# A feed-forward pass beside the output product, and evictions that stay in PSUM

### What is the reference?

```python
def attn(x):                                   # x: 2 x 8192 x 1024
    xn = (x - mu) / sqrt(var + 1e-5) * ln_g + ln_b
    x_proj, z = split(xn @ W_in.T + b_in)      # W_in: 2048 x 1024
    z = silu(z)
    B_proj = x_proj @ W_B.T * dt.mean()        # 16 states
    x_mean = causal_conv(B_proj, mean of the states' decays)
    y = (x_mean @ W_C.T + D_skip * x_proj) * z
    return y @ W_out.T + b_out + x
def ffn(x):                                    # weights ternary, activations 8 bit
    h = act_quant(x) @ weight_quant(w1).T      # 4096 x 1024
    h = silu(depthwise_conv1d(h, 3 taps) + conv_b)
    return act_quant(h) @ weight_quant(w2).T   # 1024 x 4096
x = x + layernorm(attn(layernorm(x)))
x = x + layernorm(ffn(layernorm(x)))
```

### What does the change do?

The x half of W_in is split and multiplied as a whole (40 items of 410 columns, the same groups as the z half) before any of W_out's tiles. W_out's weights are split beside the items. Its 17 tiles then run alone on TensorE, except that a first feed-forward pass of 384 tokens runs beside tiles 7 to 13, with its scale and quantisation beside tiles 14 to 17. Four more passes of 512, 512, 384 and 256 tokens follow. VectorE scales a block in place in PSUM, and the taps read PSUM; there is no b_ev buffer in SBUF any more. The maximum is taken for every block, not for every second. The square roots and reciprocals of the norms are powers of -0.5 by GpSimd, which also scales W2 for its ternary form. The buffers are laid out anew.

```diff
+NPASS = 5
+TILES = [3, 4, 4, 3, 2]
+FIRST = [0, 3, 7, 11, 14]
+COLS = [128 * n for n in TILES]
+SLOT_G = {t: list(range(5 * (t - 7), min(5 * (t - 7) + 5, 32))) for t in range(7, 14)}
+SLOT_K = 14
+SLOT_H = {15: 0, 16: 1, 17: 2}
...
-            e.dma_start(out=wr_of(j), in_=d_wout[:, (j - 8) * D:(j - 7) * D] if j < 16 else d_win[j - 16]
+            e.dma_start(out=wr_of(j), in_=d_win[j - 8] if j < 16 else d_wout[:, (j - 16) * D:(j - 15) * D]
                         ).then_inc(*WR2LD[wr_slot(j)].dma(j))
...
+    def win_col(p, g):
+        if p == 0:
+            return (4, 7, 5)[g % 3] * 512
+        return ((p * 33 + g + 1) % 2) * 1024 + shift(p)
...
-        for q in range(KD):
+        for q in range(NITEM):
             t_item(e, q)
...
         for t in range(NT):
-            u, h = unit_of(t), tile_rows(t)
-            for q in items_of(t):
-                t_item(e, q)
...
+            gs = SLOT_G.get(t, [])
+            t_wout(e, t, 0)
+            for g in gs[:3]:
+                t_ffn1_tile(e, 0, g)
+            if t == SLOT_K:
+                t_kred(e, 0)
+            t_wout(e, t, 1)
+            for g in gs[3:]:
+                t_ffn1_tile(e, 0, g)
...
-    def t_ffn1(e, w):
-            if mh == 0 and w:
-                e.wait_ge(*K_A.at("kbc", w - 1))
-            elif mh == 1:
-                e.wait_ge(*F_A.at("rbc", w))
-            elif mh > 1:
-                e.wait_ge(*F_V.at("ev", w, mh - 2))
...
+    def t_ffn1_tile(e, p, g):
+        n = COLS[p] + 2
...
+        elif g == 1:
+            e.wait_ge(*F_A.at("rbc", p))
+        else:
+            e.wait_ge(*F_V.at("conv", p, g - 2))
+        parts = ((0, 257), (257, 257)) if shift(p) else ((0, n),)
+        for k in range(KD):
+            for c, m in parts:
+                e.matmul(win(p, g, c, m), w1s_of(k, g) if p == 0 else w1_of(k, g), sb_xq.ap()[:, k * WX + c:k * WX + c + m],
+                         start=k == 0, stop=k == KD - 1).then_inc(*F_T.up("mm", p, g))
...
-                e.tensor_tensor(ev_of(w, g), psum[:, b * 512 + 255:b * 512 + 255 + WX], sb_rbc.ap(), op=ALU.mult
-                                ).then_inc(*F_V.up("ev", w, g))
...
+    def v_ev(e, p, g):
+        e.wait_ge(*F_T.at("mm", p, g))
+        if g == 0:
+            e.wait_ge(*F_A.at("rbc", p))
+        w = win(p, g)
+        e.tensor_tensor(w, w, sb_rbc.ap()[:, 0:COLS[p] + 2], op=ALU.mult).then_inc(*F_V.up("ev", p, g))
+
+    def v_conv(e, p, g):
+        hs, n = hs_of(p, g), COLS[p]
+        e.wait_ge(*F_A.at("tap0", p, g))
+        e.scalar_tensor_tensor(hs, win(p, g, 1, n), cwb[:, g * 3 + 1:g * 3 + 2], hs,
+                               op0=ALU.mult, op1=ALU.add).then_inc(*F_V.up())
+        e.wait_ge(*F_V.last())
+        e.scalar_tensor_tensor(hs, win(p, g, 2, n), cwb[:, g * 3 + 2:g * 3 + 3], hs,
+                               op0=ALU.mult, op1=ALU.add).then_inc(*F_V.up("conv", p, g))
...
+    def v_ffn1(e, p):
+        for g in range(KH + 1):
...
+                v_ev(e, p, g)
...
+            if g > 3:
+                v_max(e, p, g - 3)
+            if g:
+                v_conv(e, p, g - 1)
...
+    def g_ln(e, t):
+        h = tile_rows(t)
+        for f, which, key in ((RS4, 0, "m0"), (KK, 1, "m1")):
+            e.wait_ge(*LN_V.at(key, t))
+            e.tensor_scalar(sc(f, t)[0:h, :], mv(which, t)[0:h, 1:2], EPS, None, op0=ALU.add).then_inc(*LN_G.up())
+            e.wait_ge(*LN_G.last())
+            e.tensor_tensor(sc(f, t)[0:h, :], sc(f, t)[0:h, :], sb_cst.ap()[0:h, 1:2], op=ALU.pow
+                            ).then_inc(*LN_G.up("rs" if which == 0 else "kk", t))
```

More of the change, by code:

```diff
@@ L232, in write_program @@
     sb_xms = at("b_xms", [80, TLOC], BF16, TLOC * 2)
+    gz_low = (raw_at + 4096 + 31) // 32 * 32
+    assert gz_low + 2 * 1664 <= keep
+    place[0] = zone4
+    sb_y = at("b_y", [128, 3 * TC], F32, 3 * TC * 4)
+    gst = (TC * 4 + 31) // 32 * 32
+    gz_at = [gz_low, gz_low + gst] + [place[0] + i * gst for i in range(4)]
+    place[0] = zone4 + 12288
+    assert gz_at[-1] + TC * 4 <= place[0]
+    sb_wca = at("b_wca", [128, 1024], F32, 4096)
+    sb_wcb = at("b_wcb", [128, 1024], F32, 4096)
@@ new lines, in write_program @@
+    sb_wq8 = at("b_wq8", [128, 2 * 1024], F8, 2 * 1024)
+    gz_at.append(place[0])
+    NGZ = len(gz_at)
+    sb_gz = [over(f"b_gz{i}", [128, TC], F32, a) for i, a in enumerate(gz_at)]
+    assert gz_at[-1] + TC * 4 <= top
+    sb_wxh = over("b_wxh", [128, KD * D], BF16, zone_a)
+    sb_wxl = over("b_wxl", [128, KD * D], BF16, zone_a + 16384)
+    sb_woh = over("b_woh", [128, KD * D], BF16, zone_b)
+    sb_wol = over("b_wol", [128, KD * D], BF16, zone_b + 16384)
+    place[0] = base
+    sb_rbc = at("b_rbc", [128, 520], F32, 520 * 4)
@@ L272, in write_program @@
[L272 to L277, removed]
+    assert place[0] <= zone4 + 12288
+    sb_ha = over("b_ha", [128, 16 * 512], F32, zone_a)
+    sb_hx = over("b_hx", [128, 16 * XR // 2], F32, keep)
+    sb_w1s = over("b_w1s", [128, 16 * 2048], F8, zone_a)
+    sb_w1q = over("b_w1q", [128, 16 * XROW], F8, keep)
@@ new lines, in write_program @@
+    sb_w2q = over("b_w2q", [128, KH * D], F8, zone_b)
+    sb_hqx = over("b_hqx", [128, 16 * XR], F16, keep)
+    sb_h8x = over("b_h8x", [128, 16 * XROW], I8, keep)
+    sb_hq3 = over("b_hq3", [128, KH * 128], F16, zone1)
+    place[0] = small
+    sb_h8 = at("b_h8", [128, 2 * KH * 128], I8, 2 * KH * 128)
+    sb_kbc = at("b_kbc", [128, WT], F32, WT * 4)
+    sb_abs = at("b_abs", [128, 2 * WT], F32, 2 * WT * 4)
+    assert place[0] <= keep
+    sb_abs0 = over("b_abs0", [128, 2 * 384], F32, nc.lookup_mloc(sb_wq8).addr)
@@ L367, in write_program @@
     WCKLD = [sig("wquant_loaded0"), sig("wquant_loaded1")]
-    W2LD = [sig("w2raw_loaded0"), sig("w2raw_loaded1")]
+    W1SLD = [sig("w1s_loaded0"), sig("w1s_loaded1")]
+    W2LD = [sig(f"w2raw_loaded{k}") for k in range(4)]
+    QW_G = sig("wquant_gpsimd")
     QW_T, QW_V, QW_A = sig("wquant_tensor"), sig("wquant_vector"), sig("wquant_scalar")
@@ L491, in sync @@
                     e.dma_start(out=sb_xm32.ap()[16 * g:16 * g + 16, :], in_=s_xm).then_inc(*XMLD.dma())
-        for q in range(4):
+        for q in range(NITEM):
             s_gz(e, q)
-        for q in range(4, KD):
-            s_gz(e, q)
-        e.wait_ge(*WS_V.at(23))
+        e.wait_ge(*WS_V.end())
         for t in range(2):
@@ L499, in sync @@
         for t in range(NT + 3):
-            items = items_of(t) if t < NT else range(0)
-            for q in items[:3]:
-                s_gz(e, q)
             if 1 <= t <= NT:
                 h = tile_rows(t - 1)
-                e.wait_ge(*LN_V.at("x2", t - 1))
+                e.wait_ge(*LN_A.at("x2", t - 1))
                 e.dma_start(out=capd(s_x2, (t - 1) * 128 * D, [[D, h], [1, D]]),
@@ L539, in sync @@
                         in_=capd(s_x2, (1 + t * 128) * D, [[D, 128], [1, D]])).then_inc(*X2LD[t % 2].dma(t))
[L540 to L543, removed]
+            if t in (1, 5, 9):
+                p = (t + 3) // 4
+                e.wait_ge(*F_T.at("mm", p, KH - 1))
+                if p == 1:
+                    for k in range(2):
+                        e.wait_ge(*XQST[k].end())
+                s_xqld(e, p + 1)
         for t in range(14, 16):
@@ L724, in tensor @@
-        for t in range(12, 16):
+        t_rbc(e, 1)
+        t_xqt(e, 15)
+        for g in range(KH):
+            t_ffn1_tile(e, 1, g)
+            if g == 1:
+                t_xqt(e, 16)
+            if g:
+                for half in range(2):
+                    t_ffn2_step(e, 0, half, g - 1)
+            if g > 12:
+                for half in range(2):
+                    t_ffn2_step(e, 1, half, g - 13)
+        for half in range(2):
+            t_ffn2_step(e, 0, half, KH - 1)
+        for kh in range(KH - 13, KH):
+            for half in range(2):
+                t_ffn2_step(e, 1, half, kh)
@@ new lines, in tensor @@
+        t_kred(e, 1)
+        t_kbc(e, 1)
+        t_rbc(e, 2)
+        for half in range(2):
+            t_ffn2(e, 2, half)
+        for p in range(2, NPASS):
+            done = 0
+            for g in range(KH):
+                t_ffn1_tile(e, p, g)
+                upto = max(0, g - 1) * 8 if g < 4 else 20 + (g - 4) * 4
+                while done < upto:
+                    t_ffn2_step(e, IN_LOOP[p] + done // 64, done // 32 % 2, done % 32)
+                    done += 1
+            t = AT_EDGE[p]
+            t_ffn2(e, t, 0)
+            for kh in range(18):
+                t_ffn2_step(e, t, 1, kh)
+            t_kred(e, p)
+            for kh in range(18, 27):
+                t_ffn2_step(e, t, 1, kh)
+            t_kbc(e, p)
+            if p + 1 < NPASS:
+                t_rbc(e, p + 1)
+            for kh in range(27, KH):
+                t_ffn2_step(e, t, 1, kh)
+            if p in OVER:
+                for half in range(2):
+                    t_ffn2(e, OVER[p], half)
@@ L725, in tensor @@
+        for t in range(FIRST[NPASS - 1], 16):
```

(307 more changed lines are left out.)

790 lines of the change are left out of this document (308 added, 482 removed).

### What did one profiled run look like?

One profiled execution on the slowest core, in us unless ns is written; L12 is line 12 of the kernel. 1 busy time (PEld: TensorE's weight loads), 2 busy tenths in 40 slices (PEclk: granted clock), 3 DMA queues, 4 the chain that ended last, 5 costly groups with the idle time before them and its releaser, 6 DMA issues.

```text
span 1590.8 us, 23415 instructions; the slowest of 8 cores (1577.9 to 1590.8 us)
## 1 busy us (share of the span) xinstructions
PE 1279.7 (80%) x8148; PEld 792.2 (50%) x8148; DVE 888.4 (56%) x1449; ACT 829.7 (52%) x1118; POOL 94.3 (6%) x165
## 2 busy tenths in 40 slices
PE   2686899888995997988988965653898998898977
PEld 0273444566443764645565523443565565466433
DVE  1167421442026254545444544998797899889842
ACT  1324444486992233333444444885665667576531
POOL 0000000000001111111000100000000000000000
PEclk9667899788997998989999986997899999999989
DMA  9643567786546435454544585441001101010011
GB/s 272 200 162 102 189 226 231 203 234 201 159 107 171 130 113 178 148 169 148 185 135 149 150 235 146 159 162 64 1 1 67 67 1 54 30 52 28 27 67 66
DMA packets 86961, 206.31 MB, mean 130 GB/s; under 512 B 8471, under 2 KB 50759, under 8 KB 82668
## 3 DMA queue, kind: packets, MB, share of 16 engines
q0 software_dynamic: 26224, 113.78, 22.9%
q1 hardware_dynamic: 60620, 91.02, 18.6%
HBM read 170.99 MB, written 33.79 MB: 129 GB/s over the span
## 4 chain that ended last, share of the span: by engine, by line
PE 47%; DVE 14%; DMA 13%; ACT 11%; issue 11%; SPq 3%; DVEq 0%; ACTq 0%; POOLq 0%
PE psum L902 12%; PE psum L743 10%; PE psum L866 9%; PE psum L700 4%; DMA b_gz<-s_sz 4%; DMA f_wr<-w_in_t 4%; PE psum L653 3%; DVE b_h L1364 2%; DMA b_wca<-w_t 2%; PE psum L775 2%; DMA f_xr<-x_rev_t 2%; DMA f_lab<-s_logat 2%; DVE f_xt L1229 1%; DVE b_ev L1309 1%; DVE f_xl L1236 1%
## 5 line engine op out<-in xcount | busy, mean ns | idle before, releaser
L866 PE MATMUL psum<-b_xq,b_w1q 128*128 128x257 f16 x2048 | 260.8, 282 | 86.8 <-DVE b_ev L1309 75.9
L866 PEld LDWEIGHTS psum<-b_xq,b_w1q 128*128 128x128 fp8e4 x2048 | 201.7, 101 | 154.9 <-issue 111.6
L902 PE MATMUL psum<-b_w2q,b_hq 128*128 128x512 fp8e4 x1024 | 244.7, 388 | 12.3 <-DVE b_x2t L1400 12.3
L902 PEld LDWEIGHTS psum<-b_w2q,b_hq 128*128 128x128 f16 x1024 | 102.1, 100 | 119.3 <-issue 22.3
L1635 ACT ACTIVATE b_hs<-b_hs,c_cw 128x512 f32<-128x512 f32 x128 | 92.0, 719 | 57.2 <-DVE b_hs L1324 57.2
L1275 DVE SCALAR_TENSOR_TENSOR b_y<-psum,c_dsb,b_gz 128x256 f32<-128x256 f32 (+1 forms) x64 | 30.8, 482 | 148.4 <-PE psum L743 68.8
L1321 DVE SCALAR_TENSOR_TENSOR b_hs<-b_ev,c_cw,b_hs 128x512 f32<-128x512 f32 x128 | 95.3, 744 | 17.9 <-ACT b_hs L1629 17.8
L1324 DVE SCALAR_TENSOR_TENSOR b_hs<-b_ev,c_cw,b_hs 128x512 f32<-128x512 f32 x128 | 96.1, 751 | 14.4 <-DVE b_hs L1321 1.4
L1593 ACT ACTIVATE b_yh<-b_y 128x256 bf16<-128x256 f32 (+1 forms) x64 | 26.2, 410 | 130.3 <-DVE b_y L1275 123.5
L1629 ACT ACTIVATE b_hs<-b_ev,c_cw 128x512 f32<-128x512 f32 x128 | 90.1, 707 | 5.7 <-DVE b_ev L1309 5.7
L1309 DVE TENSOR_TENSOR b_ev<-psum,b_rbc 128x514 f32<-128x514 f32 x128 | 87.5, 686 | 5.6 <-PE psum L866 5.6
(11 more groups left out here) (225 smaller groups left out, 2009.7 us busy)
## 6 DMA issues: line engine op xcount, KB each, us to landing
f_xr<-x_rev_t POOLq DMA_DIRECT2D x15, 2048.0 KB, 11.0
f_pk<-w_t POOLq DMA_DIRECT2D x16, 1024.0 KB, 8.2
b_wca<-w_t POOLq DMA_DIRECT2D x32, 512.0 KB, 4.2
b_wcb<-w_t POOLq DMA_DIRECT2D x32, 512.0 KB, 5.9
b_wck<-w_t POOLq DMA_DIRECT2D x16, 1024.0 KB, 6.0
f_xt<-xo_t SPq DMA_DIRECT2D x5, 1640.0 KB, 9.8
s_sz<-f_o SPq DMA_DIRECT2D x40, 205.0 KB, 5.4
f_lab<-s_logat SPq DMA_DIRECT2D x16, 512.0 KB, 6.2
```

The costliest lines, as they stand in the source:

```text
L866: e.matmul(psum[:, o:o + 257], sb_w1q.ap()[:, k * DH + mh * 128:k * DH + mh * 128 + 128], x[:, c:c + 257], start=k == 0, stop=k == KD - 1) ...
L902: e.matmul(ps[4 + (t % 2) * 2 + half], sb_hq[i].ap()[:, kh * 128:kh * 128 + 128], sb_w2q.ap()[:, kh * D + half * 512:kh * D + half * 512 + ...
```

### What were the times without the change?

| what | value |
|---|---|
| time, median of two runs | 1604.87 us |
| profiled execution, its time / its span (slowest core) | 1592.41 us / 1590.8 us |
| busy: TensorE, VectorE, ScalarE, GpSimd | 80%, 56%, 52%, 6% |
| mean granted TensorE clock, per core | 0.908 to 0.917 |
| items, first to last product | 486.1 to 888.4 us |
| W_out, first to last product | 543.9 to 951.0 us |
| first feed-forward product, first to last | 959.9 to 1480.3 us |
| second feed-forward product, first to last | 1124.1 to 1581.9 us |
| 1200 to 1360 us: TensorE / VectorE / ScalarE busy | 144.34 / 138.58 / 102.37 us |
| 920 to 1000 us: TensorE / VectorE / ScalarE busy | 47.23 / 37.30 / 38.61 us |

### Faster or slower?

The edit cost 12.6% of the run time.

The changed kernel takes 1800.8 us (median of 11 runs, 1796.43 to 1809.93) against 1603.57 us for the kernel before on the same chip: a ratio of 1.1264, 95% interval 1.1226 to 1.1302. It is slower by an eighth, more than the range of the prediction allowed. In some executions the cores of one die are slower than the others, at a lower granted clock; the ratios here compare only executions without that, so they need not be the quotients of the medians.

The account below looks back on a forecast made before the run. It took TensorE's matmuls and VectorE's operations, in series at 4.9 us a block, to bound the passes after W_out. W_out's end at 1000 us plus 667 us of passes gave about 1667 us; predicted 1668 us, range 1625 to 1725.

Parts of the forecast that it names:

- The series of matmuls and VectorE: Passes after W_out: a block waits for the convolution two blocks before, so 1.8 us of matmuls come in series, 4.9 us a block.
- The clock: TensorE in the remaining passes: idle more often, it may also lose clock; no time was given for it.
- The W_out stage: VectorE's 12 us a tile, 32 blocks of about 2.3 us and three quantised tiles move its end from 960 to 1000 us.
- the x half's earlier weights: Before W_out: the x half no longer waits behind W_out's weights, which arrived until about 509 us; a gain of 25 us.
- The sum: Passes after W_out: two of 184 us, one of 150, one of 112 and 37 for the last tiles, 667 against 631.
- The 28 us: End of a 512-column pass: about 28 us for quantisation behind the blocks' 156 us, 184 us in all.
- The prediction's way to the other side: Remaining passes: product overlaps taps, 2.8 us a block, about 530 us, W_out ending at 980, 1520 us; over 2% faster 0.06.

### Why the prediction failed on the size, and what the time was

The direction was right, the time was not: 1668 us (1625 to 1725) was predicted and 1800.8 us came. The mechanism that was forecast, matmuls and VectorE's operations in series, is the main cause; the steps that failed are what the lost clock costs, put at nothing, and the length of the W_out stage, which took VectorE alone for its bound.

**The series of matmuls and VectorE: right, and the main cause.** The prediction said that TensorE may now begin a block only when the convolution of two blocks before has ended, that VectorE does this convolution last before it wants the new block, and that the 1.8 us of matmuls are therefore no longer hidden: 4.9 us a block instead of 2.8. Measured: 5.02 us at full clock. With VectorE's two taps put one step earlier in the passes after W_out, and nothing else changed, the kernel took 1591.17 us, 0.9992 of the kernel before. With that wait alone put into the kernel before, it took 1.1278 times as long, the changed kernel 1.1264. So the scaling in PSUM costs next to nothing by its operations (0.70 us against 0.686, taps 0.744 and 0.751 as before); it costs because the window of a block stays occupied until its last tap, and the order on VectorE was left as it was.

**The clock: named, but priced at nothing; this term was missing from the sum.** The prediction said that TensorE "may also lose clock" and added no time. In the two 512-column passes the granted clock was 0.78 and 0.85, and blocks whose matmuls ran at 1.2 GHz took 3.58 us for them and 6.6 us in all. In a series each microsecond that the matmuls lose lengthens the block. VectorE waited 98.3 us for TensorE over the 31 timed blocks of the first long pass, 3.17 a block, and 83.2 us over 30 blocks in the second, 2.77 a block, where 2.21 is the wait at full clock: about 30 and 17 us. Whether TensorE's idle time lowers the clock was tested: with five more matmuls in each gap of these passes the clock rose to 0.90 and 0.96, the second pass became 15.5 us shorter and the kernel 1.1% faster. The Trainium skill ("TensorE: Matmul & The Clock Gate", section "What's actually happening") says that the clock is gated by how busy TensorE has been lately. The run with the gaps filled agrees, but the busy share alone does not tell when the clock falls here: it was 0.98 in the pass of 384 columns with TensorE busy 65% of the time, 0.85 in the second long pass with 68%.

**GpSimd beside VectorE: not in the prediction at all.** The scaling of W2 on GpSimd in the first long pass holds up VectorE's maximum, which took 1035 ns on average there and 683 in the pass after: 31 x 0.352 = 11 us. The maxima that no such operation meets take 0.68 us there too.

**The W_out stage: mis-sized by 30 us.** The prediction let the passes begin at 1000 us, by VectorE's work: 12 us a tile of W_out and 2.3 us a block, so 23.5 us for each of the seven tiles with five blocks beside them. The first product of the first long pass came at 1030.2 us on the slowest core, 10 to 24 us earlier on the others, and from one of those tiles to the next it took 28.0 to 29.5 us. VectorE did not bound them: between 837.97 and 866.07 us it was busy for 18.53 of 28.10 us. The trace shows a wait that the prediction did not have:

```profile
856.87 1.06 ACT L1676 ACTIVATE b_wca<-b_wca 128x1024 f32<-128x1024 f32 x1 [2.76 <-DMA b_wca<-w_t]
...
857.92 1.03 ACT L1748 ACTIVATE b_ha<-psum,c_cw 128x384 f32<-128x384 f32 x2
...
858.59 0.62 DVE L1442 SCALAR_TENSOR_TENSOR b_ha<-psum,c_cw,b_ha 128x384 f32<-128x384 f32 x1 [5.36 <-ACT b_ha L1748]
...
860.07 5.20 PE L1026 MATMUL psum<-b_xq,b_w1s 128*128 128x386 f16 x16 [6.94 <-DVE b_ha L1445]
```

ScalarE's tap 0 stands behind its sum over a piece of W2, which waits for the transfer of that piece; VectorE's tap waits for tap 0, and TensorE's next block for the taps, 6.94 us here and 36.8 us in all between 780 and 966 us. No run moved that sum, so what it would give is not shown. The 25 us that the prediction gave to the x half's earlier weights came at least in part: in the 30 us from 486 on TensorE was busy for 26.29 us instead of 11.27.

**The sum.** From there to the end the prediction had 667 us (184, 184, 150, and 149 for the last pass and its tail); it was 778 us (247, 210, 158, 163). Of the 63 and 26 us too many in the two long passes, the clock explains about 30 and 17 and GpSimd 11; of the rest, some 30 us, 11 lie between the first product and the first scaling of the first long pass (1030.2 to 1041.2), 8 are 5.02 us a block instead of 4.9, and 7 and 2 the ends of the two passes (39.8 and 35.0 us from the last scaling to the next pass, 5 of them the last block, where 28 had been put behind it). The last few, and the 8 and 14 us of the two short passes, were not separated. The 28 us could have been seen to be low: the passes before were 134 us apart, 44 more than 32 blocks of 2.8 us.

**The gain that the regrouping could bring.** The prediction's way to the other side was blocks of 2.8 us, 530 us for the remaining tokens and 1520 us in all (its own terms, 980 and 530, give 1510). With the taps one step earlier, so that the matmuls overlap, the kernel reached 1591.17 us, no gain over before. Its trace shows why: the 384 tokens beside W_out put the first block of the next pass at 1025.7 us instead of 980.2, 46 us later (40 us by the median of the eight cores, 1017.6 against 977.1), and the remaining 1664 tokens took 561 us instead of 611 for 2048, 49 us less. In even stretches a block costs 3.1 us instead of 2.8; from the first to the last scaling of a long pass it is 3.59 us on average, where the passes before had 3.02 to 3.10 and the first of them, beside the preparation of W2, 3.44, and each pass pays its end again.

### What carries over to other kernels?

When an operation is moved to work in place in a PSUM window, the window is freed by its last reader, not by the first operation: move that reader forward in its engine's program as well, so that it isn't the last thing this engine does before it wants the next window. Two windows overlap nothing if the release of one and the demand for the other stand back to back in one in-order stream. And where a wait leaves TensorE idle, price the matmuls behind it at half clock too (here 3.58 us instead of 1.96), since in a series the clock is paid in full.

### What did the runs show of the hardware?

VectorE's maximum, with two inputs in SBUF, takes 0.68 us alone, but 1.88 us when GpSimd's scaling of W2 runs at the same time. From the timeline of the changed kernel's first long pass:

```profile
1204.09 0.70 DVE L1437 TENSOR_TENSOR psum<-psum,b_rbc 128x514 f32<-128x514 f32 x1 [2.21 <-PE psum L1026]
...
1204.70 1.88 DVE L1453 TENSOR_TENSOR b_acc<-b_acc,b_abs 128x512 f32<-128x512 f32 x1
...
1204.92 1.12 POOL L1873 TENSOR_SCALAR b_wck<-b_wck,t_colw 128x1024 f32<-128x1024 f32 x1
```

The maximum lasts longer by about the GpSimd operation's 1.12 us, and the operation itself keeps its length. Eight of the 31 maxima of this pass are like this; where only the last 0.50 us of the operation falls into the maximum, it takes 1.06 us (at 1064.52). In the kernel with five more matmuls in each gap 16 of 31 were lengthened so, to an average of 1365 ns; (1365 - 683) x 31 = 21 us, which is why many blocks of its first long pass took 6.2 us at full clock, 5.02 and 1.2. With VectorE's taps one step earlier, the same operation meets a tap instead, which reads one input from PSUM: 45 taps overlap it in the first long pass, and all of them stay at 0.75 us:

```profile
1101.05 1.13 POOL L1870 TENSOR_SCALAR b_wck<-b_wck,t_colw 128x1024 f32<-128x1024 f32 x1
...
1101.43 0.75 DVE L1442 SCALAR_TENSOR_TENSOR b_hx<-psum,c_cw,b_hx 128x512 f32<-128x512 f32 x1 [0.29 <-ACT b_hx L1745]
```

The Trainium skill ("SBUF — State Buffer", section "SBUF: two separate sides") says that VectorE and GpSimd share a pair of SBUF ports under an exclusive lock, which an operation of VectorE with two SBUF inputs needs, and that the one that starts first holds it. The trace agrees on which operations meet. On who goes first it differs: the profile has the maximum starting 0.22 us ahead and yet the longer one, though starts on GpSimd are rough in this profile. (Where the GpSimd operation starts 0.6 us after the maximum, near its end, as with the taps one step earlier, the maximum keeps its 0.68 us.)

Not expected either: in the changed kernel the granted clock differed between passes in which TensorE was about equally busy. In the pass of 384 columns, with blocks of 4.0 us, it was 0.98 with TensorE busy for 103.31 of 158 us; in the second long pass 0.85 with 149.63 of 220 us. What tells the two apart was not tried.

```profile
1487.00:1645.00 158.00, 103.31 (x520) 49.39 (x521) 94.77 (x157) 71.03 (x110) 6.06 (x18) 0.98 0.09 31
```
